# Exponentials ahead of the copies out of PSUM in ScalarE's slot order, cross-attention phase

## What was changed

In row 1 of ScalarE's table the exponentials move from the end of the slot to a place ahead of the steps for transposed tokens, queries and keys. The copy of probabilities and the step for values stay ahead of the exponentials. No other engine's table changes, nor does any instruction.

```diff
@@ ACT_ORDER, row 1
             (("probs", "cross", (0, 4)), ("v", "v_out", (0, 0)),
-             ("xt1", "xt1_out", (0, 0)), ("qk", "k_out", (0, 0)),
-             ("xt0", "xt0_out", (0, 0)), ("exp", "exp", (0, 0))),
+             ("exp", "exp", (0, 0)), ("xt1", "xt1_out", (0, 0)), ("qk", "k_out", (0, 0)),
+             ("xt0", "xt0_out", (0, 0))),
```

## The program it belongs to

```python
x = x + attn(layernorm(x))                    # (4, 512, 256) view, 16 heads of 64, blocks of 128 tokens
# cross-attention: 16 heads of 16, keys and values from ctx, masked
Q = proj(layernorm(x), Wq, bq); K = proj(ctx, Wk, bk); V = proj(ctx, Wv, bv)
scores = einsum('bhqd,bhkd->bhqk', Q, K) / sqrt(16)
probs = softmax(where(mask, scores, -1e9))    # 16 heads x 16 batches of 128 x 128
x = x + (probs @ V) @ Wo.T + bo
x = x + ffn(layernorm(x))                     # 8 experts, hidden width 512, exact gelu
```

## The kernel as it stood

| | |
|---|---|
| median of 3 runs | 861.42 us |
| the profiled execution's own time | 861.42 us |
| its span | 859.6 us |
| TensorE busy (matmul) | 815.2 us, 95% |
| ScalarE busy | 491.5 us, 57% |
| VectorE busy | 440.0 us, 51% |
| GpSimd busy | 227.9 us, 27% |
| 380 to 400 us: TensorE, ScalarE, VectorE, GpSimd busy, of 20 us | 18.07, 17.77, 15.01, 12.11 |
| chain that ended last, 340 to 500 us: share of ScalarE's exponentials (L1127) | 18.7% |
| the same: share of ScalarE's query and key step (L1099) | 3.5% |

### Its profile

How to read it: one execution, slowest core, us unless ns; L and a number is a source line. 1 busy time by engine, 2 the same in 40 slices (tenths; PEclk the granted TensorE clock), 3 DMA queues, 4 the chain that set the end, 5 groups by cost and what they waited for, 6 DMA issues and landing times.

```text
span 859.6 us, 16891 instructions
## 1 busy us (share of the span) xinstructions
PE 815.2 (95%) x6171; PEld 710.3 (83%) x6171; DVE 440.0 (51%) x903; ACT 491.5 (57%) x1564; POOL 227.9 (27%) x221
## 2 busy tenths in 40 slices
PE   8989999999999987888887999999999999999998
PEld 7778888887888876777775799999999899999997
DVE  4565565466456556777777454552233322342223
ACT  5646555454555544888888567554544455444543
POOL 3444333223233445577674510000000000000000
PEclk9999999999999998999999999999999999999999
DMA  6311000000000056666562143200000000000000
GB/s 201 98 50 39 1 2 2 1 2 1 2 26 2 1 105 166 157 146 178 100 181 79 49 111 98 62 26 2 1 1 1 24 0 0 0 26 1 1 1 25
DMA packets 22890, 42.22 MB, mean 49 GB/s; under 512 B 3353, under 2 KB 3873, under 8 KB 22817
## 3 DMA queue, kind: packets, MB, share of 16 engines
q1 hardware_dynamic: 21936, 40.64, 18.1%
q10 hardware_dynamic: 880, 0.60, 0.2%
HBM read 30.35 MB, written 10.49 MB: 48 GB/s over the span
## 4 chain that ended last, share of the span: by engine, by line
PE 76%; ACT 7%; DVE 6%; POOL 4%; issue 4%; DMA 1%; SPq 0%; ACTq 0%; POOLq 0%; DVEq 0%
PE Y L720 26%; PE A L720 24%; PE S L720 11%; ACT probs L1127 6%; PE T L847 5%; PE S L838 4%; PE O L881 3%; POOL probs L1553 2%; DVE xn L1232 2%; PE S L819 1%; DMA wst<-in_pieces 1%; PE S L826 1%; ACT arena L1099 1%; PE O L868 1%; DVE arena L1321 1%
## 5 line engine op out<-in xcount | busy, mean ns | idle before, releaser
L1127 ACT ACTIVATE probs<-S,nm 128x128 f32<-128x128 f32 x512 | 180.3, 384 | 106.8 <-DVE nm L1292 105.4
L720 PEld LDWEIGHTS Y<-arena,PT 128*128 128x128 f32 x1536 | 199.9, 191 | 11.4 <-DVE PT L1204 1.4
L1204 DVE TENSOR_TENSOR PT<-probs,PT 128x512 fp32r<-128x512 f32 x128 | 89.6, 700 | 227.6 <-ACT PT L1184 227.5
L720 PE MATMUL Y<-arena,PT 128*128 128x256 f32 x1536 | 204.0, 283 | 0.4
L1553 POOL TENSOR_TENSOR probs<-probs,rinv 128x512 f32<-128x512 f32 x128 | 134.0, 1049 | 244.3 <-DVE rinv L1297 244.1
L720 PE MATMUL A<-XT,arena 128*128 128x512 f32 x612 | 160.6, 397 | 0.0
L1184 ACT ACTIVATE PT<-probs 128x512 fp32r<-128x512 f32 x128 | 80.8, 631 | 103.7 <-PE Y L720 103.3
L720 PEld LDWEIGHTS A<-XT,arena 128*128 128x128 f32 x612 | 108.0, 189 | 17.8
L1127 ACT ACTIVATION_READ_ACCUMULATOR probs<-S,nm 128x1 f32 x512 | 115.0, 225 | 0.0
L1292 DVE TENSOR_REDUCE nm<-S 128x4 f32<-128x512 f32 x128 | 85.0, 685 | 38.7 <-PE S L826 26.9
L720 PE MATMUL S<-XT,arena 128*128 128x512 f32 x384 | 99.7, 395 | 0.0
(11 more groups left out here) (124 smaller groups left out, 981.6 us busy)
## 6 DMA issues: line engine op xcount, KB each, us to landing
wst<-in_pieces SPq DMA_DIRECT2D x43, 256.0 KB, 2.6
stage<-arena SPq DMA_DIRECT2D x32, 256.0 KB, 2.4
arena<-stage SPq DMA_DIRECT2D x51, 128.0 KB, 4.1
arena<-stage SPq DMA_DIRECT2D x21, 256.0 KB, 3.9
craw<-in_ctxT SPq DMA_DIRECT2D x4, 512.0 KB, 4.1
out<-craw SPq DMA_DIRECT2D x8, 256.0 KB, 2.0
xs<-in_x SPq DMA_DIRECT2D x3, 512.0 KB, 4.7
craw<-in_pieces SPq DMA_DIRECT2D x6, 256.0 KB, 2.6
```

Of the source, the lines that this page charges most:

```text
L720: mm = pe.matmul(acc, lhs[a], rhs[b], start=first and i == 0, stop=last and i == 2, skip_group_check=shared)
L1127: last = act.activation(probs[:, ring(ph, g, n), u * P:(u + 1) * P], S[n % 2][:, u * P:(u + 1) * P], ACT.Exp, bias=nm[:, n % 4, u:u + 1], ...
L1204: dve.tensor_tensor(out_, src, hi.bitcast(F32), ALU.subtract).then_inc(sem_, 1)
```

## Expected

It took the cross-attention chain alternating between ScalarE and TensorE as the bound, with VectorE's lateness outweighing the removed waits: about 1.7 us a group, 5 us over three groups. It predicted 865.8 us, range 860.5 to 869.5.

## Measured

Change in run time: +0.57%.

The changed kernel takes 866.38 us (864.36 to 867.19), against 861.42 us before (859.98 to 862.63), five executions of each: ratio 1.0057, 95% interval 1.0043 to 1.0070. It is slower by about 5 us. The profiled execution of the changed kernel is the longest on record, 867.98 us, and that of the kernel before took 861.42 us; their spans are 866.2 and 859.6 us. The traces so show a difference of 6.6 us where the medians differ by 5.0 us. The busy time of ScalarE is 491.9 us (before 491.5) and that of VectorE 438.4 us (before 440.0), so the work of neither grew.

What follows compares the result with a forecast made beforehand.

Steps and rivals of the forecast that it cites:

- The path of the loss: Cross-attention: ScalarE's later query or key step makes VectorE wait, delaying its copy and the next transposes; slower by over 0.3%: chance 0.65.
- the sum: Delays add up through ScalarE's next copy and exponentials: about 1.7 us a group, 5 us over three groups.
- the transposed tokens: Two slots of the cross-attention that handle transposed tokens: a loss of 0.1 to 0.2 us each.
- slot 6: Cross-attention: 0.57 us wait gone, but transposes start at 394.1 where they started at 393.88; about 0.2 us net loss.
- The wait of TensorE for the exponentials: Before the scores, 11.5 us in 25 waits; removing 0.57 us over about 16 slots would be worth 8 us at most.
- slot 8: Cross-attention: VectorE's copy ends at about 398.7 where the transposes started at 397.79; a loss of 0.7 to 0.9 us.
- slot 12: Cross-attention, where VectorE also has the layer-norm sums: a loss of about 0.6 us.
- The upper bound on the gain: Cross-attention: the 0.57 us wait removed over about 16 such slots, worth 8 us at most.
- the strongest way to the other side: Transposes and GpSimd's scaling have more slack, VectorE's lateness is absorbed, about half the waits goes: 856 us; faster: chance 0.15.

## Afterwards

### Why the prediction was right

The forecast was slower, 865.8 us, in a range of 860.5 to 869.5 us; 866.38 us was measured, beside 861.42 us before. The path of the loss, from ScalarE through VectorE's order to TensorE's transposes, is the one that was forecast. Several sizes along it were not, and that the sum fits is partly luck.

**The main cause.** ScalarE's copies of queries and keys out of PSUM moved behind 1.5 us of exponentials. VectorE takes its instructions in order and its next one, the remainder of the same bank, needs ScalarE's result; so it stood idle for 15.0 us in 12 waits that the cross-attention did not have before, and 5.4 us more for the transposed tokens. Its copy of transposed probabilities, next in its order, emptied the transpose bank late, and TensorE's transposes waited 12.6 us for it instead of 4.6 us. With ScalarE's new order kept and only VectorE's remainders put one slot later, behind that copy, the kernel took 861.05 us beside 860.81 us for the kernel before (ratio 1.0004, interval 0.9981 to 1.0028) instead of a ratio of 1.0057. The same VectorE order with the old ScalarE order took 862.01 us beside 860.81 us, so it is no gain of its own. The Trainium skill, Perfetto Trace Analysis, section Tensor Engine Instruction (MATMUL, LD_WEIGHTS), says that ScalarE, VectorE and GpSimd are strictly first in, first out; the trace agrees, as VectorE idled 1.43 us at slot 6 (394.53 to 395.96) though the transposed probabilities that it was to copy next were ready from 394.94 us.

**The wait of TensorE for the exponentials goes.** The prediction said that the scores would no longer stand waiting for ScalarE's exponentials; that wait fell from 11.5 us in 25 times to 1.7 us in 4.

**What slots 6 and 8 lose.** The prediction put slot 6 at about 0.2 us net, the removed wait already taken off; it lost 0.16 us (from the scores of slot 6 to those of slot 8, in either group). It put slot 8 at 0.7 to 0.9 us; it lost 0.43 us. There the term was mis-sized, as it took the delay of the transposes for the loss of the slot. The transposes did start 0.89 us later against the scores of slot 8 (402.28 less 397.84, 4.44 us, instead of 397.79 less 394.24, 3.55 us). But the scores of slot 10 had stood 0.84 us behind the start of those transposes, as they waited for exponentials, and now follow 0.38 us behind it, so only 0.43 us were lost.

**What slot 12 loses.** Forecast about 0.6 us, measured 0.63 us. The prediction named only VectorE's layer-norm sums. The trace shows two queues: the transposes wait 1.03 us for VectorE's late copy, and GpSimd waits 2.21 us for the late variance with its next scaling behind it, for which the following transposes wait 0.17 us. This second queue costs more than that: GpSimd is still 0.43 us behind the scores in slot 0 of the next group, VectorE's copy there ends so much later, and the scores of slot 2 lose another 0.43 us, which the prediction had at nothing.

**The transposed tokens.** Forecast 0.1 to 0.2 us in each of two slots. Between slots 2 and 6, which hold them and one key step, the change lost only 0.06 to 0.08 us. With only the steps for transposed tokens moved, the kernel took 861.52 us beside 860.81 us and a group lost 0.21 to 0.23 us; with only the query and key step moved it took 864.92 us beside 860.81 us and a group lost 1.58 to 1.61 us.

**The sum.** Forecast 1.7 us a group and 5 us in all; the traces show 1.75 and 1.77 us in the slots of the third and fourth groups and 6.46 us in all, where the medians differ by 4.96 us. The prediction's terms add up to 1.7 to 2.1 us a group, with none for the key step in slot 2, and 5 us on top of 861.42 us are 866.4 us and not the 865.8 us that it gave; it does not say why it took less. The sum per group is close in part because errors offset each other: slot 8 was put too high by 0.3 to 0.5 us and the transposed tokens by 0.1 us or more, and the 0.43 us between slots 0 and 2 were not forecast at all. The second group also had 1.02 us of waiting for stacked keys and queries, which was not forecast either. They are staged from the remainders, which were late, and such waits came to 2.7 us where the remainders were put a slot later still. Whether the other executions of the changed kernel have this wait is not known.

**The upper bound on the gain.** The prediction allowed at most 8 us if all the waits for exponentials were worth their length, and named 856 us as the strongest way to the other side. With VectorE's remainders put behind its copy, a pair of slots gained only 0.2 us where the wait had been 0.57 us: ScalarE then runs from its copy through both sets of exponentials with no idle time, where before it had idled 0.63 us ahead of the copy. And late-landing keys and queries took 2.7 us in three waits. So even this more favourable order was worth nothing measurable (861.05 us beside 860.81 us).

What stays open: how much of the loss would come from late inverse sums alone. With the copy alone put ahead of the remainders and the inverse sums left behind them, the kernel took 861.31 us beside 861.73 us, but there the inverse sums were hardly late. Nor was it tried whether an earlier transfer of the rounded halves of keys and queries would turn the remaining 0.2 us a pair into time.

### What to carry to other kernels

Before a step is moved back on one in-order engine, look at who reads its result and what stands behind that reader in its own order: the reader's whole queue moves back with it. Here a wait of 0.57 us was removed from TensorE and one of 0.55 to 1.25 us came back one instruction group later, through an engine that is busy only 51% of the time. With both orders moved together the loss went, and no gain was left. So the length of a wait is only an upper bound on what its removal gives: look also at how full the first engine is over a round of the loop. And follow the late results to the end: here one of them, the variance, held up a third engine, which cost 0.43 us a group four slots after the step that was moved.

### What the runs showed of the hardware

VectorE's normalisation of tokens (L1232, 128x256 f32, SBUF to SBUF) has no fixed duration: over the kernel before it took 376 to 1,374 ns. The twelve of them in the experts' phase, where no GpSimd instruction runs beside them, took 406 to 413 ns. The long ones stand beside GpSimd's instructions of two operands. At slot 0 of the third group two normalisations together took 2.06 us before the change:

```profile
376.51 1.04 POOL L1553 TENSOR_TENSOR probs<-probs,rinv 128x512 f32<-128x512 f32 x1 [0.32 <-DVE rinv L1297]
...
376.93 2.06 DVE L1232 TENSOR_SCALAR xn<-xs,mv,rstd 128x256 f32<-128x256 f32 x2
...
377.50 1.34 POOL L1568 TENSOR_TENSOR arena<-oraw,arena 128x512 fp32r<-128x512 f32 x1
...
378.91 0.68 DVE L1302 COPY probs<-T 128x512 f32<-128x512 f32 x1
```

In the kernel after the same instructions took 2.33 us:

```profile
379.25 0.67 POOL L1562 CAST arena<-oraw 128x512 fp32r<-128x512 f32 x1
...
379.89 1.03 POOL L1553 TENSOR_TENSOR probs<-probs,rinv 128x512 f32<-128x512 f32 x1
...
380.03 2.33 DVE L1232 TENSOR_SCALAR xn<-xs,mv,rstd 128x256 f32<-128x256 f32 x2
...
380.88 1.33 POOL L1568 TENSOR_TENSOR arena<-oraw,arena 128x512 fp32r<-128x512 f32 x1
...
382.29 0.68 DVE L1302 COPY probs<-T 128x512 f32<-128x512 f32 x1
```

In both, GpSimd works during all but about 0.1 us of the pair, and the pair ends 0.15 us after GpSimd's subtraction (378.99 and 378.84; 382.36 and 382.21). The same pair of the fourth group ends 0.14 us behind it before and 0.16 us after. So the pair does not set its own end, GpSimd does: its scaling began 0.42 us ahead of the pair before and 0.14 us ahead of it after, 0.28 us less, and the pair is 0.27 us longer. Where a pair ran beside GpSimd's cast alone (449.83 us before, the cast from 449.61 us) it took 0.85 us. This fits that the kernel lost 0.43 us from slot 0 to 2 in each of the third and fourth groups, as GpSimd's scaling was 0.43 us later there against the scores of slot 0, and nothing (+6.47 to +6.45) in the drain, where the pair took 1.87 us before and 1.86 us after. And with VectorE's remainders one slot later, where the variance is not late (GpSimd waited 0.92 us for it at slot 12 of the third group and not 2.21 us), GpSimd idles 0.31 us ahead of its scaling again, the next pair takes 2.06 us (415.34 to 417.40) and nothing is lost between slots 0 and 2 (+1.00 to +0.76). No experiment changed GpSimd's order alone, and the spans of GpSimd in a profile are rough. The Trainium skill, GPSIMD Engine Reference, section 1. Specifications, says that GpSimd's SBUF interfaces are shared with VectorE and that the two contend when VectorE runs in a two-port mode or has two SBUF inputs; that the normalisations take 2.06 and 2.33 us in pairs beside GpSimd's work, where one alone takes 0.41 us, agrees with it, and which of the two cases they are no run here shows.
